# First attention, even cores: the softmax denominators inverted by a VectorE reciprocal in place of ScalarE's logarithm and exponential

### Which function is being tuned?

```python
# x: (4, 4096, 1024), H = 16 heads of DK = 64
Q, K, V = proj(W_q), proj(W_k), proj(W_v)
scores = einsum('bhqd,bhkd->bhqk', Q, K) * DK ** -0.5
scores = where(causal, scores, -inf)
attn = softmax(scores, axis=-1)                 # exp(s) / sum(exp(s))
out = einsum('bhqk,bhkd->bhqd', attn, V)
x = _layernorm(x + out @ W_o.T)
...                                             # two local-attention layers, then a LayerNorm
```

### What was edited?

On even cores the two ScalarE activations of each pair go, with their places in ScalarE's list. `divide` on VectorE now waits for the loaded `rd` itself, takes the reciprocal in place and multiplies, as odd cores did before. Nothing changes on odd cores.

```diff
-        self.HOLD, self.DIVAT, self.INVAT = (10, 7.0, 6) if back else (8, 7.0, 5)
+        self.HOLD, self.DIVAT = (10, 7.0) if back else (8, 7.0)
...
-    BYACT = R.resident
...
             @block.scalar
             def _(a):
-                def inverse(k):
-                    i = k % NB
-                    w = AT[k // 8][3]
-                    a.wait_ge(rd_ld[i], 32 * (k // NB + 1))
-                    a.activation(out=rd[i][:, 0:w], in_=rd[i][:, 0:w], func=AF.Ln).then_inc(den_ln, 1)
-                    a.wait_ge(den_ln, k + 1)
-                    a.activation(out=rd[i][:, 0:w], in_=rd[i][:, 0:w], func=AF.Exp,
-                                 scale=-1.0).then_inc(rinv, 1)
-
...
-                inv_at = {}
-                for k in range(NP):
-                    inv_at.setdefault(min(P.ends[k] + R.INVAT, P.NS - 1), []).append(k)
...
-                    if BYACT:
-                        for k in inv_at.get(n, []):
-                            inverse(k)
...
                     i = k % NB
                     t, hp = P.pairs[k]
                     w = AT[t][3]
-                    if BYACT:
-                        v.wait_ge(rinv, k + 1)
-                    else:
-                        v.wait_ge(rd_ld[i], 32 * (k // NB + 1))
-                        v.reciprocal(out=rd[i][:, 0:w], in_=rd[i][:, 0:w]).then_inc(rinv, 1)
-                        v.wait_ge(rinv, k + 1)
+                    v.wait_ge(rd_ld[i], 32 * (k // NB + 1))
+                    v.reciprocal(out=rd[i][:, 0:w], in_=rd[i][:, 0:w]).then_inc(rinv, 1)
+                    v.wait_ge(rinv, k + 1)
                     if k >= NAB:
                         v.wait_ge(f_done, o_end((k - NAB) // 8) + 1)
```

More of the change, by code:

```diff
@@ L648, in stage_attn @@
     rd_ld = [B.sem(f"att_den_spread{i}") for i in range(2)]
-    den_ln = B.sem("att_den_ln")
     rinv = B.sem("att_den_inverse")
```

### What does the profiler show before the change?

One profiled execution on the slowest core, in us unless ns is written; L12 is line 12 of the kernel. 1 busy time (PEld: TensorE's weight loads), 2 busy tenths in 40 slices (PEclk: granted clock), 3 DMA queues, 4 the chain that ended last, 5 costly groups with the idle time before them and its releaser, 6 DMA issues. The chain is left out here.

```text
span 2850.2 us, 47430 instructions; the slowest of 8 cores (2807.2 to 2850.2 us)
## 1 busy us (share of the span) xinstructions
PE 2508.6 (88%) x15200; PEld 1324.8 (46%) x15284; DVE 1456.7 (51%) x2706; ACT 1219.9 (43%) x1889; POOL 398.7 (14%) x513
## 2 busy tenths in 40 slices
PE   6898988898664399968999999989996999999996
PEld 2433333333442266634555555446663555555542
DVE  1444544444241377758634443357775753444468
ACT  1545756687462178764111111127875411111143
POOL 3000000000010001033211110210103420111022
PEclk9999999999886699989999999999997999999998
DMA  9223241221434800040022220210005016522013
GB/s 147 57 76 88 66 101 48 70 71 34 116 75 97 208 13 9 13 75 15 1 34 34 45 38 1 45 23 13 13 9 90 1 16 109 91 45 38 1 43 106
DMA packets 145011, 155.02 MB, mean 54 GB/s; under 512 B 10702, under 2 KB 119680, under 8 KB 144644
## 3 DMA queue, kind: packets, MB, share of 16 engines
q0 software_dynamic: 61120, 73.97, 16.4%
q1 hardware_dynamic: 82612, 76.91, 9.6%
q10 hardware_dynamic: 1040, 1.06, 0.1%
HBM read 183.73 MB, written 34.40 MB: 77 GB/s over the span
## 5 line engine op out<-in xcount | busy, mean ns | idle before, releaser
L2231 ACT ACTIVATE EF_gl<-psAll,pvc 128x427 bf16<-128x427 f32 (+1 forms) x264 | 163.5, 619 | 910.8 <-PE psAll L2173 891.3
L933 ACT ACTIVATE EA_ex<-psAll 128x1024 bf16<-128x1024 f32 (+4 forms) x600 | 447.3, 767 | 219.5 <-PE psAll L835 94.8
L2325 DVE SCALAR_TENSOR_TENSOR EF_h<-psAll,pvc,EF_gl 128x427 bf16<-128x427 f32 (+1 forms) x264 | 175.0, 663 | 568.4 <-ACT EF_gl L2231 553.4
L2301 DVE TENSOR_TENSOR EX<-EX,psAll 128x427 f32<-128x427 f32 x480 | 262.1, 591 | 3.7 <-PE psAll L2149 3.7
L2169 PE MATMUL psAll<-EXB,EWA 128*128 128x427 bf16 x1056 | 216.4, 348 | 21.1 <-DVE EXB L2308 14.4
L2149 PE MATMUL psAll<-EF_h,EF_WB 128*128 128x427 bf16 (+1 forms) x1056 | 228.9, 346 | 2.4 <-DVE EF_h L2325 2.0
L1767 ACT ACTIVATE EL_ex<-psAll,bias_l 128x1024 bf16<-128x1024 f32 (+3 forms) x240 | 209.3, 892 | 49.3 <-PE psAll L1700 48.3
L2173 PE MATMUL psAll<-EXB,EWA 128*128 128x427 bf16 x1056 | 216.8, 349 | 0.0
L2149 PE MATMUL psAll<-EF_h,EWA 128*128 128x427 bf16 x1056 | 214.5, 345 | 0.0
L2169 PE MATMUL psAll<-EXB,EF_WB 128*128 128x427 bf16 (+1 forms) x1056 | 213.5, 345 | 0.0
L1656 PE MATMUL psAll<-EXB,EWA 128*128 128x256 bf16 (+1 forms) x1280 | 162.7, 280 | 55.5 <-PEq L1099 47.5
(11 more groups left out here) (177 smaller groups left out, 3563.8 us busy)
## 6 DMA issues: line engine op xcount, KB each, us to landing
EWA<-w POOLq DMA_DIRECT2D x54, 256.0 KB, 8.3
EX<-x0spill POOLq DMA_DIRECT2D x6, 1708.0 KB, 13.2
y<-EX SPq DMA_DIRECT2D x12, 854.0 KB, 4.1
EA_lr<-rspill SPq DMA_DIRECT2D x18, 512.0 KB, 4.3
x0spill<-EA_lr SPq DMA_DIRECT2D x18, 512.0 KB, 5.7
EF_WB<-w POOLq DMA_DIRECT2D x36, 256.0 KB, 7.5
EA_xr<-xk SPq DMA_DIRECT2D x24, 256.0 KB, 3.4
EA_rd<-denspill SPq DMA_DIRECT2D x48, 128.0 KB, 3.0
```

Source lines behind the costliest of these rows:

```text
L933: a.activation(out=ex[n % NEX][:, :, lo:w], in_=B.ps[:, 2 * (n % 2):2 * (n % 2) + 2, lo:w], func=AF.Exp, scale=0.125).then_inc(exp_d, 1)
L2231: a.activation(out=gl[n % 2][0:cw, 0:w], in_=gate, func=AF.Gelu, bias=B.pcol(l, PV_B1G, c0 // 128)[rows, :]).then_inc(gelu, 1)
L2301: v.tensor_add(out=xs, in0=xs, in1=src).then_inc(rsd, 1)
L2325: v.scalar_tensor_tensor(out=h2[i % 2][0:cw, k, 0:w], in0=B.bank(n % 2)[0:cw, 0:w], scalar=B.pcol(l, PV_B1A, c0 // 128)[0:cw, :], in1=gl[n ...
```

### What were the times without the change?

| what | value |
|---|---|
| median of 3 runs | 2856.54 us |
| the profiled execution's own time | 2852.36 us |
| its span on the slowest core (core 4) | 2850.2 us |
| even cores 0, 2, 4, 6 | 2845.7, 2840.0, 2850.2, 2846.9 us |
| odd cores 1, 3, 5, 7 | 2814.4, 2807.2, 2825.2, 2810.5 us |
| mean granted clock of core 4 | 0.943 |
| TensorE, VectorE, ScalarE busy on core 4 | 88%, 51%, 43% |

### What happened to the run time?

Change in run time: +0.72%.

The kernel got slower: the ratio of its time to the time before is 1.0072, 95% interval 1.0048 to 1.0096. The profiled execution took 2877.4 us and the others beside it 2874.4 to 2877.1 us; runs in which a die's granted clock fell for the whole run are left out. The forecast was 2832 us, range 2818 to 2858, so the time fell outside it and on the other side.

A forecast was written before the change was run, and what follows sets the result against it. The even cores were taken to set the end; 30 and 12 us gained less 10 and 6 us lost made about 26 us, taking 2856.5 to about 2831 us, close to the odd cores' floor. Predicted 2832 us, range 2818 to 2858.

The forecast's parts named there:

- the gain counted from the third tile on: Even cores' first attention: 12 us gained from 235 to 765 us and 30 us in the last tile, 765 to 890 us.
- 26 us of gain forecast: Even cores' first attention: sum of gains in the middle and last tiles less losses in the first two, about 26 us.
- The even cores set the end: Whole kernel: core 4 runs 2850.2 us against 2825.2 us for the longest odd core, so even cores' gains count.
- The reciprocals cost 3.35 us at 512 columns and about 134 us in all: VectorE, even cores: 48 reciprocals, lengths scaled by columns from the odd cores' 3.35 us at 512, add about 134 us.
- ScalarE stops holding TensorE back: Even cores: ScalarE's 82.7 us wait for denominators goes, and it keeps feeding TensorE, which waited 49.8 and 42.5 us for exponentials.
- Only VectorE waits for the load of the denominators then: After the change only VectorE waits for that DMA, held as long as ScalarE was, plus 3.35 us, delaying group evictions.
- Gain of 30 us in the last tile: 765 to 890 us: ScalarE's 30.1 us of waiting and 6 us of inversions go; 30 us gain counted.
- Gain of 12 us, net, in the middle: 235 to 765 us: ScalarE's 41 us of waiting goes, less group evictions delayed by VectorE; 12 us gain counted.
- Loss of 10 us in the first tile and 6 us in the second: First two tiles: 3.35 us more per pair fills VectorE in the first, evictions held behind it; 10 and 6 us lost.
- The way to the other side: Rival: VectorE, held by DMA wait and reciprocal, costs TensorE 2 us for each of 40 pairs; near 2880 us, no separate chance.

### Why was the prediction wrong: from the third tile on it booked a gain, and the reciprocal's length took it?

The main cause: each pair's reciprocal takes 1.8 to 3.35 us in VectorE's in-order queue, and that costs TensorE more over the first attention than the freed ScalarE gives back. With a 0.41 us multiplication in the reciprocal's place, everything else of the change kept, the six query tiles of an even core took 766.7 us where the changed kernel's took 821.1 and the kernel before took 798.1 (means of the even cores, one profiled run of each). The reciprocal's length costs 54.4 us, the freed ScalarE gives 31.4 us, and the difference is 23.0 us; the even cores' spans went up by 24.1 us, from 2845.7 to 2869.8 us. The kernel as a whole went up by 0.7% (ratio 1.0072, interval 1.0048 to 1.0096).

The step that failed is the gain counted from the third tile on, 12 us in tiles three to five and 30 us in the last, 42 us in all. These four tiles lost 5.4 us instead (636.7 to 642.1 us). That is 47 of the 49 us between the 26 us of gain forecast and the 23 us lost. With the short multiplication the four tiles gained 29.5 us, so the freed ScalarE was worth less than was booked. The reciprocal's length cost them 34.9 us; the prediction had it as a correction in tiles three to five and as nothing in the last.

Point by point, as the prediction put it:

- *The even cores set the end.* Right. Before the change they took 2840 to 2850 us, the odd ones at most 2825, and a gain would have ended at an odd core: with the reciprocal's length taken away the even cores took 2815 to 2821 us and an odd one, at 2836.9 us, came last.
- *The reciprocals cost 3.35 us at 512 columns and about 134 us in all.* Right. They took 1.76 to 3.35 us each and 135.3 us together on core 6. The slope, (3354 - 1757) / (512 - 258), is 6.3 ns for a column, while the constant multiplication took 0.41 us in the median. The Trainium skill, page "VectorE: DVE Perf Modes", section "First, the fixed hardware budget", says that the reciprocal is an iterative divide with a repeat count of 8. If that meant eight cycles for a column, an estimate with the page's clock of 0.96 GHz would be 512 x 8 / 0.96 = 4.3 us. The trace has 3.35 us, so this reading of the count is too high, and the measurement decides.
- *ScalarE stops holding TensorE back.* Right in mechanism. TensorE's waits for exponentials fell from 88.9 to 12.3 us. This is the term that persuaded, since it was a visible wait.
- *Only VectorE waits for the load of the denominators then, held as long as ScalarE was.* True after the change, but not new to VectorE. It had already stood 110.3 us until ScalarE had inverted them, and stood 64.1 us after. What the change added to VectorE is the reciprocal, not the wait.
- *Gain of 30 us in the last tile.* Mis-sized. The tile went from 171.7 to 165.9 us, and to 158.2 with the reciprocal's length gone. The 50.0 us of waiting for ScalarE turned into 39.8 us of waiting for VectorE: for the divided pair, which waits for the same late load as ScalarE did, and for the norm's sums, whose own load had not landed. Removing VectorE's wait for the denominators gave this tile 18.6 us, though 18.2 us of waiting for the norm's sums stayed. ScalarE's wait had covered both: with it put back beside the reciprocals, TensorE waited 0.4 us for a divided pair in this tile and not at all for the norm's sums.
- *Gain of 12 us, net, in the middle (third to fifth tile).* Wrong in sign: they went from 465.0 to 476.2 us. The freed ScalarE is worth 16.0 us there, and the reciprocal's length costs 12.4, 10.3 and 4.5 us, 27.2 us together.
- *Loss of 10 us in the first tile and 6 us in the second.* The sum came close, 17.6 us for 16, partly by luck. The first lost 5.6 us and the second 12.0, so the order was wrong, and so was the measure. The prediction took VectorE's busy share, 28.3 of 50 us, and looked for the tile where the reciprocals would fill it. No tile was filled, and the third, which had been put among the gains, lost 12.1 us. In the second tile of core 4 VectorE was busy 73.9 of 121.9 us, and TensorE still stood idle for 22.4 us against 12.8 before. As I read it, what counts is the length of one block, up to 3.35 us and two multiplications behind it, against the slack of what is queued behind that. Whether the same VectorE time in shorter pieces would cost less was not tried.
- *The way to the other side: VectorE, held by the load and the reciprocal, costs 2 us for each of the 40 pairs before the last tile and more than that tile gives, near 2880 us.* The direction and the kind of wait came, with 2877 us. The figure is partly luck: 80 us less the last tile's 30 would give about 2907. The five tiles before the last lost 28.8 us, of which the length is 46.7 us, 1.2 us for each pair, and the freed ScalarE gave 17.9 us back. Of the two causes it names, the length did it early: with VectorE's wait for the denominators taken away and the reciprocals kept, the first three tiles kept 25.5 of their 29.7 us of loss. Taking the wait away gave 19 us in the last tile and 9 us in the fourth.

How the block holds up what follows can be read in the trace of the changed kernel, core 4, VectorE in the second tile and then TensorE:

```profile
133.45 3.35 DVE L945 RECIPROCAL EA_rd<-EA_rd 128x512 f32<-128x512 f32 x1
136.91 0.68 DVE L949 TENSOR_TENSOR EA_ab<-EA_na,EA_rd 64x512 bf16<-64x512 f32 x1
137.62 0.69 DVE L951 TENSOR_TENSOR EA_ab<-EA_nb,EA_rd 64x512 bf16<-64x512 f32 x1
138.34 0.56 DVE L969 CAST EA_Q<-psAll 128x384 bf16<-128x384 f32 x1
138.82 0.68 DVE L935 TENSOR_SCALAR EA_na<-psAll 65x512 f32<-65x512 f32 x1
```

```profile
133.84 1.48 PE L883 MATMUL psAll<-EWA,EA_W 128*128 128x384 bf16 x8
135.81 0.22 PE L856 MATMUL psAll<-EA_ex,EA_V 128*128 128x128 bf16 x1
139.64 0.32 PE L852 MATMUL psAll<-EA_ex,EA_V 128*65 128x384 bf16 x1 [2.45 <-DVE EA_na L935]
```

The cast of a group of projections starts at 138.34 us, though its eight matmuls were done at 135.3; nothing but the queue puts it behind the division. The Trainium skill, page "Perfetto Trace Analysis", section "Tensor Engine Instruction (MATMUL, LD_WEIGHTS)", says of the execution queues of ScalarE, VectorE and GpSimd that they "are strict FIFO"; the cast agrees. TensorE, with the next pair's values, waits 2.45 us for the last pair's copy out of PSUM, whose matmuls were done at 136.0 us. That copy stands in the same queue, and it also needs one of the two buffers that this very division frees, the division being that of the pair two before. So more room in the queue alone would not have let it go earlier; the two were not taken apart.

Not all of the loss is waiting. Of the 54.4 us between the kernel with the short multiplication and the changed one, 42.0 us are idle time of TensorE and 12.4 us are matmuls that ran longer; in the second tile of core 4 the granted clock stood at 0.93 with the reciprocals and at 0.97 without them. Which of the gaps lowers the clock was not tried.

### What carries over to other kernels?

When work moves from one in-order engine to another, price its length there in every stage, and for what waits behind it, not only in the stage where the engine looks fullest; a free 40% of the engine's time didn't cover it here. A wait that is removed may have been hiding others, so before its time is booked as a gain, look for the next thing that the freed engine will ask for, and whether the same late transfer feeds it. Look also at whether the engine that takes the work over was already waiting for that transfer. And where one stage has short rounds and another long ones, a change can lose in the one and gain in the other: here, with it made in the last three tiles alone, the profiled run showed 16.1 us of gain in those tiles and no loss in the first three, though the whole kernel's time didn't differ measurably.

### What was not expected?

- The relief and the cost don't add. The freed ScalarE gave 31.4 us where VectorE had only short work for the denominators, and 15.4 us where it had the reciprocals; the reciprocals cost 54.4 us with ScalarE free and 38.4 us with ScalarE still waiting.
- The odd cores run the same program in all of these kernels, yet on one chip they averaged 2823.3 us at a granted clock of 0.945 beside the kernel before, and 2831.4 us at 0.943 beside the one with the short multiplication, whose even cores were 34 us faster on average (2851.4 to 2817.0 us). The cause was not looked for. It means that the floor that the odd cores set isn't fixed: the even cores' gain of 34 us moved the kernel by 0.5% only.
- A reciprocal of bf16 ones into bf16 took as long as that of f32 denominators: 1.75 to 3.35 us over the same sizes.
